# Graph layer on one core: count groups interleaved with visit groups, and one-hot waits taken from a register

### What is the reference?

```python
dst = jnp.minimum((2500 * uniform(...) ** 2.0).astype(int32), 19999)
_o = jnp.argsort(dst, stable=True); src = src[_o]; dst = dst[_o]
edge_type_8 = randint(..., (80000,), 0, 8)

def _L0_gnn_ref(x, src, dst, etypes, basis, comp, loop_weight, bias_param):
    W = jnp.einsum('rb,bio->rio', comp, basis)       # 8 relations, 4 bases
    H = jnp.einsum('ni,rio->nro', x, W)
    msg = H[src, etypes]
    agg = jax.ops.segment_sum(msg, dst, num_segments=N_NODES)
    return agg + x @ loop_weight + bias_param

x = x + _L0_gnn_ref(_layernorm(x), src, dst, edge_type_8, ...)
x = x + _L0_ffn_ref(_layernorm(x)[None], ...)[0]
x = x + _L1_gnn_ref(_layernorm(x), edge_index, ...)  # same edges: sums of rows by dst
x = x + _L1_ffn_ref(_layernorm(x)[None], ...)[0]
```

### Which lines change?

The count groups are no longer all done first. Count group 0 runs first; then visit group 1, count group 1, visit group 2, count group 2, and so on up to count group 4. VectorE, TensorE and ScalarE all follow this order. Count groups use banks 2 and 5 only (one pair in place of two), and visit groups 1 to 4 alternate between two bank pairs in place of three. Each half of the counts has a buffer of its own. `head_products` and `head_basis` move: the first product behind visit group 3 and count group 3, the second behind visit group 5. ScalarE hands out slots one group ahead in this stage, growing to the usual three. The counters of count pairs get registers of their own.

Apart from that, VectorE's wait for a free one-hot buffer is taken from a new register `freed`. It equals `made` at a group's first pair and at its first loop trip, and `made` + 2 at later trips: so the first loop trip waits for the use of the visits four back, where it waited for those two back; later trips wait as before. It costs one more register instruction per pair.

```diff
+HBANK = (2, 5)
@@ one-hots on VectorE
+            def psum_of(lane):
+                return (lane - 1) % 2 if lane < JT else (lane - JT + 2) % DEEP
...
-            for h in range(HGN):
+            def head_lane(h):
                 v = dve.value_load(visit[0:1, h:h + 1], min_val=VISIT_MIN, max_val=VISIT_MAX)
...
                     head_hots(h, c)
-            dve.reg_mov(made, 0)
+
+            head_lane(0)
             dve.wait_ge(weight_ok, SETS)
 
             def hots(g, col, deep, base):
-                n = dve.snap(made, min_val=0, max_val=NGRP * PAD)
-                behind = base + 1
+                n = dve.snap(freed, min_val=0, max_val=RING + NGRP * PAD)
                 for u in range(2):
                     c = bass.ds(col + u, 1)
-                    dve.wait_ge(key_used, n + (u + behind))
+                    dve.wait_ge(key_used, n + (u + 1))
...
-                    dve.wait_ge(used, n + (u + behind + RING - KBUF))
+                    dve.wait_ge(used, n + (u + 1 + RING - KBUF))
...
                 dve.reg_add(made, made, 2)
+                dve.reg_add(freed, made, base)
...
+                dve.reg_mov(freed, made)
                 hots(g, first, deep, 0)
                 with dve.Fori(first + 2, end, 2) as c:
                     hots(g, c, deep, 2)
...
                     hot_lane(0, 0, lane, (lane - FG) % DEEP, words[lane % JT])
-                    if lane - FG < HBN:
-                        head_counts(lane - FG)
+                    if lane < HGN:
+                        head_lane(lane)
+                    if 0 <= lane - JT + 1 < HBN:
+                        head_counts(lane - JT + 1)
@@ slots and evictions on ScalarE
-            for h in range(HGN):
-                head_evict(h)
...
-            feed_rest()
-            for g in range(FG + 1, FG + AHEAD):
-                feed_most(g)
-                if g < FG + AHEAD - 1:
+            head_evict(0)
...
+            for lane in range(FG, HEAD):
+                if lane <= JT + 1:
                     feed_rest()
-            for lane in range(FG, HEAD):
-                evictions(0, 0, lane, (lane - FG) % DEEP)
+                    feed_most(lane + 1)
+                if lane == JT + 1:
+                    head_bases(HBN - 1)
+                turned_and_evicted(0, 0, lane, psum_of(lane))
+                if lane < HGN:
+                    head_evict(lane)
+                if lane == JT - 2:
+                    head_rows(0)
+                if lane == JT - 1:
+                    head_bases(0)
+                if lane == JT:
+                    head_rows(1)
+                if lane == JT + 1 or lane > JT + 2:
+                    feed_rest()
+                    feed_most(lane + min(AHEAD, lane - JT + 1))
...
@@ TensorE
-            for h in range(HGN):
+            def head_group(h):
...
-                if h >= 2:
-                    pe.wait_ge(head_ev, 2 * (h - 1))
+                if h:
+                    pe.wait_ge(head_ev, 2 * h)
                 head_visits(h, True)
                 with pe.Fori(2, visits, 2):
                     head_visits(h)
...
-            pe.wait_ge(head_ev, 2 * HGN)
-            pe.wait_ge(xn_ok, 2)
-            pe.reg_mov(summed, 0)
...
+            head_group(0)
...
             for lane in range(HEAD):
                 if lane % JT == 0:
                     words = tile_words(pe, lane)
                 if lane >= FG:
-                    group(0, 0, lane, (lane - FG) % DEEP, words[lane % JT])
-                    if lane - FG < 2 * HBN:
-                        (head_products, head_basis)[(lane - FG) % 2]((lane - FG) // 2)
+                    group(0, 0, lane, psum_of(lane), psum_of(lane - 1), words[lane % JT])
+                if FG <= lane < HGN:
+                    head_group(lane)
+                if lane == JT - 2:
+                    head_products(0)
+                if lane == JT - 1:
+                    head_basis(0)
+                if lane == JT:
+                    head_products(1)
```

More of the change, by code:

```diff
@@ L187, in gnn_ffn_kernel @@
         strips = adj.anew().take(NT * NH).rearrange("p (s n) -> p s n", s=NT)
-        HEAD_AT, ROW_AT = FG * GP // 2 + 1, NH - ROW
-        STAGE, COUNT_AT = HEAD_AT, ROW_AT - 2 * HBW * R
+        ROW_AT = NH - ROW
+        STAGE, COUNT_AT = JT * GP // 2 + 1, ROW_AT - sum(HW) * R
         def stage(first, count, words, parts=P, at=0):
@@ L202, in gnn_ffn_kernel @@
         rows_out16 = adj.anew().take(NT * NH, TP, BF16).rearrange("p (s n) -> p s n", s=NT)[:, :, 2 * ROW_AT:2 * NH]
-        count_of = [strips[0:TP, :, COUNT_AT + i * HBW * R:COUNT_AT + (i + 1) * HBW * R] for i in range(2)]
+        count_of = [strips[0:TP, :, COUNT_AT + i * HBW * R:COUNT_AT + i * HBW * R + w * R] for i, w in enumerate(HW)]
         strips_i = adj.anew().take(NT * NH, P, I32).rearrange("p (s n) -> p s n", s=NT)
@@ L769, in _ @@
                                             ALU.is_equal).then_inc(rel_ok, 1)
-            made = dve.alloc_register("made")
+            made, head_made, freed = (dve.alloc_register(n) for n in ("made", "head_made", "freed"))
             dve.reg_mov(made, 0)
+            dve.reg_mov(head_made, 0)
             dve.wait_ge(consts, 18)
@@ L777, in head_hots @@
             def head_hots(h, col):
-                n = dve.snap(made, min_val=0, max_val=NGRP * PAD)
+                n = dve.snap(head_made, min_val=0, max_val=NGRP * PAD)
                 at = dve.snap(n % 4 * 2, min_val=0, max_val=6)
@@ L787, in head_hots @@
                                             ALU.subtract, ALU.is_equal).then_inc(head_key, 1)
-                dve.reg_add(made, made, 1)
+                dve.reg_add(head_made, head_made, 1)
             def head_counts(b):
@@ L792, in head_counts @@
                 with nc.allow_low_precision(reason="whole numbers of at most 254, tested by the row sums of the evictions"):
-                    nc.vector.tensor_reduce(AT[:, :, b * HBW:b * HBW + HW[b]], count_of[b % 2][:, :, 0:HW[b] * R].rearrange("p t (n r) -> p t n r", r=R),
+                    nc.vector.tensor_reduce(AT[:, :, b * HBW:b * HBW + HW[b]], count_of[b].rearrange("p t (n r) -> p t n r", r=R),
                                             AX, ALU.add).then_inc(head_red, 1)
-            for h in range(HGN):
+            def head_lane(h):
                 v = dve.value_load(visit[0:1, h:h + 1], min_val=VISIT_MIN, max_val=VISIT_MAX)
@@ L1243, in evict_turned, with turned_and_evicted @@
                                      ACT.Copy).then_inc(zt_ev, 1)
-            def evictions(at, tile, lane, deep):
+            def turned_and_evicted(at, tile, lane, deep):
                 if isinstance(tile, int) and lane == FG:
@@ L1252, in evictions @@
                 evict(at, tile, lane, deep)
-                if isinstance(tile, int) and lane - FG < 2 * HBN:
-                    (head_rows, head_bases)[(lane - FG) % 2]((lane - FG) // 2)
+            def evictions(at, tile, lane, deep):
+                turned_and_evicted(at, tile, lane, deep)
                 feed_rest()
@@ L1267, in head_evict @@
                     col = 2 * h + i
-                    nc.scalar.activation(count_of[b % 2][:, i * NT // 2:(i + 1) * NT // 2, slot_at:slot_at + HGP * R],
-                                         bank[2 * (h % 2) + i][0:TP, 0:HK2].rearrange("p (t n) -> p t n", n=HGP * R), ACT.Copy,
+                    nc.scalar.activation(count_of[b][:, i * NT // 2:(i + 1) * NT // 2, slot_at:slot_at + HGP * R],
+                                         bank[HBANK[i]][0:TP, 0:HK2].rearrange("p (t n) -> p t n", n=HGP * R), ACT.Copy,
                                          accum_out=over[:, over_col(col):over_col(col) + 1]).then_inc(head_ev, 1)
@@ L1280, in head_bases @@
                                          bank[7][:, D + k * QS * NB:D + k * QS * NB + HW[b] * NB].rearrange("p (n b) -> p b n", b=NB), ACT.Copy).then_inc(hs_ev, 1)
-            for h in range(HGN):
-                head_evict(h)
[L1284 to L1287, removed]
-            feed_rest()
-            for g in range(FG + 1, FG + AHEAD):
-                feed_most(g)
-                if g < FG + AHEAD - 1:
-                    feed_rest()
-            for lane in range(FG, HEAD):
-                evictions(0, 0, lane, (lane - FG) % DEEP)
+            head_evict(0)
+            act.wait_ge(x0_t, 1)
+            nc.scalar.activation(sums[0][:, :, NB, :], bank[6][:, 2 * P:2 * P + KD * TP].rearrange("p (k n) -> p k n", k=KD),
+                                 ACT.Copy).then_inc(xn_ok, 1)
+            for lane in range(FG, HEAD):
+                if lane <= JT + 1:
+                    feed_rest()
+                    feed_most(lane + 1)
[13 more added lines that the diff above has]
+                    feed_most(lane + min(AHEAD, lane - JT + 1))
+                if lane == JT + 2:
+                    for ahead in (2, 3):
+                        feed_rest()
+                        feed_most(lane + ahead)
             with act.Fori(0, BODIES) as i:
```

(41 more changed lines are left out.)

### What did one profiled run look like?

The page is one execution under the profiler, slowest core; times in us unless marked ns, Lnnn a source line. Parts: engine busy times, 40 slices in busy tenths (PEclk is TensorE's granted clock), DMA queues, the critical chain, the costliest instruction groups (busy, mean ns, idle before and its releaser), DMA issues.

```text
span 1631.6 us, 33378 instructions
## 1 busy us (share of the span) xinstructions
PE 1353.9 (83%) x5731; PEld 808.1 (50%) x5732; DVE 854.3 (52%) x2548; ACT 422.1 (26%) x1310; POOL 605.3 (37%) x651
## 2 busy tenths in 40 slices
PE   2768877887898889979898169894999789997998
PEld 1535444454555556655565037554444454445555
DVE  8665665666666566656564379715500340013765
ACT  2311222222233333323333031120200330014433
POOL 3215777777777676665665510000000000000000
PEclk7599999999999999989999599997999999999999
DMA  3413444444444444433333500001000000001000
GB/s 90 132 37 92 129 131 131 130 132 130 131 130 132 115 123 120 111 110 89 110 103 97 92 1 1 1 0 31 1 0 0 0 0 0 0 0 52 13 25 25
DMA packets 44123, 112.13 MB, mean 69 GB/s; under 512 B 11570, under 2 KB 24761, under 8 KB 44013
## 3 DMA queue, kind: packets, MB, share of 16 engines
q0 software_dynamic: 28224, 94.76, 21.4%
q1 hardware_dynamic: 15789, 16.15, 3.5%
HBM read 105.11 MB, written 5.76 MB: 68 GB/s over the span
## 4 chain that ended last, share of the span: by engine, by line
PE 45%; issue 30%; DVE 9%; DMA 7%; POOL 3%; DVEq 2%; ACTq 2%; ACT 1%; POOLq 0%; SPq 0%
PE bank L1547 14%; PE bank L1542 8%; DMA mid<-h_table,slots 6%; PE bank L1573 4%; PE bank L1813 3%; PE bank L1696 3%; POOL mid L508 2%; DVE low L900 2%; PE bank L1607 2%; DVE low L897 2%; PE bank L1686 2%; PE bank L1794 1%; PE bank L1619 1%; PE bank L1848 1%; DVE stats L594 1%
## 5 line engine op out<-in xcount | busy, mean ns | idle before, releaser
L508 POOL DMA_INDIRECT mid<-h_table,slots x578 | 555.2, 960 | 306.0 <-ACT slots L1198 174.8
L1547 PE MATMUL bank<-mid,rows 128*100 x1424 | 441.7, 393 | 0.2
L812 DVE TENSOR_SCALAR mid<-rows,low 128x500 bf16<-128x500 uint16 x712 | 262.9, 369 | 268.9 <-PE bank L1542 164.4
L1542 PE MATMUL bank<-mid 128*128 128x500 bf16 x712 | 276.8, 389 | 112.8 <-SPq L404 74.7
L1547 PEld LDWEIGHTS bank<-mid,rows 128*100 128x100 f32 x1424 | 227.8, 172 | 94.7 <-issue 42.3
L1767 PE MATMUL bank<-adj,mid 125*128 (+1 forms) x1200 | 257.2, 376 | 10.4 <-DVE mid L980 9.8
L814 DVE SCALAR_TENSOR_TENSOR rows<-node_no,dst_of,low 128x100 f32 (+1 forms) x712 | 227.9, 320 | 31.9 <-PE bank L1547 13.2
L1198 ACT ACTIVATE slots<-src_of (+1 forms) x578 | 118.3, 205 | 364.8 <-PE bank L1547 289.4
L1767 PEld LDWEIGHTS bank<-adj,mid 125*128 (+1 forms) x1200 | 116.7, 97 | 150.3 <-DVE mid L980 10.1
L1542 PEld LDWEIGHTS bank<-mid 128*128 x712 | 70.3, 99 | 212.5 <-issue 183.7
L491 POOL TENSOR_TENSOR rstd<-veps,half 125x4 f32 (+1 forms) x20 | 20.2, 1012 | 323.3 <-DVE veps L602 323.3
(11 more groups left out here) (295 smaller groups left out, 1462.5 us busy)
## 6 DMA issues: line engine op xcount, KB each, us to landing
mid<-h_table,slots POOLq DMA_INDIRECT x578, 2.9
h_table<-adj SPq DMA_DIRECT2D x5, 560.0 KB
X<-in_x SPq DMA_DIRECT2D x5, 448.0 KB
out_dram<-X SPq DMA_DIRECT2D x5, 448.0 KB
mid<-in_L_ffn_w SPq DMA_DIRECT2D x2, 1024.0 KB
rows<-in_L_gnn_basis SPq DMA_DIRECT2D x1, 1024.0 KB
adj<-in_L_ffn_eW SPq DMA_DIRECT2D x1, 512.0 KB
adj<-in_L_ffn_eb SPq DMA_DIRECT2D x1, 500.0 KB
```

What stands on the lines that cost most here:

```text
L508: pool.indirect_dma_start(ring[:, u, :], None, h_table, bass.IndirectOffsetOnAxis(slots[:, u:u + 1], 0)).then_inc(gathered[u], 16)
L812: nc.vector.tensor_scalar(hot_key[:, base + u, :], key_win[:, deep, :], key_of[:, c], None, ALU.is_equal).then_inc(key_hot, 1)
L1542: mm(bank[deep][:, 0:KEYS], ring_bytes[:, bass.ds(at[u] + 4 * D, 2 * P)].bitcast(BF16), hot_key[:, base + u, :], start=new and u == 0, sto ...
L1547: mm(bank[3 + deep][0:BW, 0:D], hot_rel[:, base + u, :], ring_bytes[:, bass.ds(at[u], 4 * D)].bitcast(F32), start=new and u == 0, stop=Tru ...
```

### How fast was the old version?

| | before |
|---|---|
| median of 3 runs | 1638.15 us |
| lowest, highest | 1630.84, 1638.91 us |
| the profiled execution's own time | 1633.32 us |
| its span in the profile | 1631.6 us |
| TensorE busy | 1353.9 us (83%) |
| VectorE busy | 854.3 us (52%) |
| GpSimd busy | 605.3 us (37%), of which L508, the gathers: 555.2 us in 578, mean 960 ns |
| ScalarE busy | 422.1 us (26%) |

### Faster or slower?

The edit saved 1.6% of the run time.

| | before | after |
|---|---|---|
| median of the runs | 1638.14 us (4) | 1610.99 us (4) |
| lowest, highest | 1630.84, 1638.91 us | 1606.15, 1614.83 us |
| the profiled execution's own time | 1633.32 us | 1606.15 us |
| its span in the profile | 1631.6 us | 1604.5 us |

The ratio is 0.9842, 95% interval 0.9814 to 0.9869: 1.6% faster, 27 us of the medians.

What follows compares the result with a forecast made beforehand. The prediction took GpSimd's gathers to set the pace: 41 us idle less 5 and 8 us gives 28 us, plus 0 to 3 us for the four-back wait; likeliest 1610 us, range 1598 to 1624 us.

Steps and rivals of the forecast that it cites:

- Gathers pace the visits, and GpSimd stands idle some 41 us during the counts: GpSimd issues a gather per 1.2 us from 140 us on; before, about 41 us idle while only counts run.
- 5 us until the first slot is free after the change: At GpSimd's restart near 98 us: about 5 us given back from the 41 us until a slot is free.
- 8 us in which the ring is full later: Estimated 8 us given back while TensorE is in a count group or one of two products of 8.7 us.
- The ring is full because TensorE is away and there are only 17 slots: Reason given for the 8 us: TensorE is in counts or products while the ring holds only 17 slots.
- The whole stage behind moves forward with the gathers: The next stage is paced by the same gathers, so the whole 28 us should carry to the end.
- The four-back wait is worth 0 to 3 us: VectorE's one-hot buffer wait: 0 to 3 us, as TensorE's 18 one-hot waits, 23.8 us, are long at group starts.
- The strongest way to be slower: Visit/count hand-overs: six or seven more cost some 50 us against the 41, giving 1648 us; chance of slower 0.04.

Runs made afterwards that it cites:

- The count cut: Count groups 1 to 4 cut to one pair of visits each: kernel before 1610.46 us (ratio 0.9849), kernel after 1596.23 us (ratio to before 0.976).

### Why was the prediction right in its total and wrong in its split?

The forecast was 1610 us (1598 to 1624), and the kernel took 1610.99 us. The total came out right by luck: two terms were off by about the same amount in opposite directions. Work moved under the gathers cost 20 us where 8 us were given, and the four-back wait gained about 8 to 12 us where 0 to 3 us were given.

**The main cause** is that GpSimd's gathers, which set the pace of the visit groups, no longer stand still while the edges of group 0 are counted. Between two gathers GpSimd stood still for 41.7 us before, because no ring slot came free while only counts ran, and for 26.8 us after. With the new order of count and visit groups alone, the kernel took 1621.4 us against 1638.4 us (ratio 0.9908, 0.9873 to 0.9943, 15 us by the ratio), and every visit group from the tenth on came 11 to 16 us earlier. The second cause is the four-back wait: alone it gave 1627.7 us (ratio 0.9949, 0.9928 to 0.9969), nearly all of it in the last half of the groups. Its lead, the time by which the one-hots of a visit group end earlier than in the kernel before, is 1.5 us at group 45 and 13.3 us at group 99.

Point by point:

- *Gathers pace the visits, and GpSimd stands idle some 41 us during the counts, all of it on the path.* Right. The trace has 41.7 us, in two pieces: 37.0 us up to 128.7 us and 4.7 us up to 134.3 us. When count groups 1 to 4 were cut to one pair each in the kernel before, the idle time fell by 24.5 us to 17.2 us and the time by 25 us (by the ratio). That the last 17 us are on the path was not tested.
- *5 us until the first slot is free after the change.* Nearly: 6.8 us.
- *8 us in which the ring is full later.* This term failed. It measured 20.0 us, in three places: beside the first product (7.8 and 0.8 us), behind count group 4 (2.0 and 1.4 us), beside the second product (7.3 and 0.8 us). The forecast named the cause, counts and products of 8.7 us with 17 slots, but its 8 us had no working. A gather is issued every 1.25 us. When visit group 3 ended, at about 168.9 us, only seven handed-out slots were still to be gathered, and GpSimd was done with them at 178.5 us; the count group and the product that follow kept TensorE from using any slot until 184.6 us. Products cut to a fifth in the kernel after (part of the sum left out) gave 1601.4 us, 9.6 us less, with 4.4 us of the 20.0 left. The same cut in the kernel before gave a ratio of 0.9995 (0.9975 to 1.0016). So the change put on the path a cost that had been free: it gains 35 us at the first visit group and gives 20 of them back by the seventh.
- *The ring is full because TensorE is away and there are only 17 slots.* True of the larger part. Part of the 20 us is ScalarE's own order: it hands out slots one group ahead and first waits for the end of the count group or product. ScalarE at the end of the first product, in the kernel after:

```profile
184.81 0.38 ACT L1285 ACTIVATE low<-bank 120x256 f32<-120x256 f32 x1 [7.71 <-PE bank L1648]
185.29 0.20 ACT L1208 ACTIVATE slots<-src_of  x1
187.00 0.20 ACT L1208 ACTIVATE slots<-src_of  x1 [1.51 <-PE bank L1572]
```

  The slot handed out at 185.29 us was free since visit group 3 had ended. A slot can be handed out when the visit 17 back has been used; by a count of the visits used at each such instruction, one slot lay free in this way here, two behind count group 4 and three beside the second product. That is at most some 7 us of gathers at 1.25 us each, an estimate that no kernel here tests.
- *The whole stage behind moves forward with the gathers.* Right. With the order alone the lead is 15.2 us at group 45 and 15.6 us at group 99.
- *The four-back wait is worth 0 to 3 us, as TensorE waits for one-hots only 18 times, for 23.8 us, mostly at VectorE's group starts.* Wrong: about 8 us by the ratio (5 to 12), 10.7 us by the medians. The long ones of these waits do stand at the first visit of a group, as forecast (nine of 1.7 to 2.8 us). The step that failed was to take the listed waits of TensorE for all that it loses. A visit's three matmuls show 0.38, 0.39 and 0.39 us of busy time each, yet the visits follow each other in 0.64 us: the records overlap. A visit that comes 0.3 us late, a step of 0.95 us in place of 0.64, hardly shows in the list: between 620 and 860 us the step to the fifth visit was over 0.8 us in 25 of the 27 groups that have one, and only three of these 25 have a listed wait before it. The four-back wait alone brought the mean of that step from 0.94 to 0.79 us. The listed waits for one-hots even rose, from 23.8 to 39.8 us, in the faster kernel. The Trainium skill warns of busy time as a measure of how close a kernel is to the roofline, in "Perfetto Trace Analysis", in its opening note: "matmul busy time (the `TensorMatrix` row) is a bad metric, because matmuls are pipelined". This case agrees: from 140 to 583 us of the kernel before TensorE was busy for 366.5 of 443 us (83%), in a stretch paced by gathers. In "TensorE: Matmul & The Clock Gate", section "Single matmul latency", the Trainium skill gives (398 + N) / 2.4 ns for one bf16 matmul of N columns on the full array at full clock, an estimate of 374 ns for the 500 columns here; the timeline has 0.37 to 0.38 us, the latency of one matmul and not its share of the engine.
- *Why only late?* From group 7 to about group 40 GpSimd has no gap over 0.6 us in its gathers, and what VectorE gains is waited away on the next gather; with the wait alone the lead is within 2.4 us of nothing up to there. Later groups have fewer visits (28 in group 1, six or four from group 34 on) to a fixed share of other work, and gathers hold TensorE up less: its listed waits for them are 61.4 us from 140 to 583 us of the kernel before and 13.4 us from 583 to 905 us. That TensorE sets the pace there is read from this and was not tested by itself.
- *The strongest way to be slower: six or seven more hand-overs of some 7.6 us each.* It did not come. The hand-over in the kernel before was itself read too long: TensorE stood idle for 4.9 us there, not 7.6, as its first visit starts where the 3.8 us of issue end. In the kernel after TensorE waits 1.3 to 1.4 us at each change from visits to counts, for VectorE's first one-hots of counts. From counts to visits it waits 3.2 us at the first change, 0.7 us at the next two, nothing behind the first product and 3.1 us behind count group 4.

**What stays open.** Why the short products gave 9.6 us when their lead at group 45 was 11.2 us and 15.6 us of gaps went; the growth of the lead in later groups is smaller there (8.4 us against 11.8 us), but single profiles scatter by about 3 us. The count cut shows that with less counting the products beside it find the ring emptier (8.5 us of waits for slots behind 160 us in place of 23.3), so counts and products share the 20 us and can't be given parts of it that add up. Whether a product in smaller pieces between the visits, or slots handed out further ahead, would win back any of this was not tried.

### What carries over to other kernels?

When an engine that sets the pace stands still because its buffer is full, moving other work under it gains the idle time less what the moved work makes it stand still later: add up each block of moved work against the time in which what is empty of the buffer runs full, here at most 17 slots at 1.25 us, and look whether the engine that hands out the slots waits for the moved work itself. Work that was free in the old order, as the two products were, can be on the path in the new one, so test its worth in both. And for short delays on a pipelined engine read the distance between the starts of its instructions, not its listed idle time.

### What was not expected of the hardware?

At the hand-over from counts to visits the granted clock of TensorE fell, although it had stood still for only a few microseconds. The kernel before, four stretches:

```profile
120.00:126.50 6.50, 4.40 (x19) 2.16 (x18) 2.17 (x7) 1.35 (x5) 0.00 (x0) 1.00 0.00 0
126.50:131.60 5.10, 0.25 (x3) 0.13 (x1) 0.00 (x0) 1.17 (x5) 0.95 (x1) 0.67 0.12 32
131.60:134.40 2.80, 2.74 (x7) 1.70 (x8) 1.03 (x3) 0.20 (x1) 0.05 (x1) 0.50 0.00 0
134.40:138.00 3.60, 3.54 (x15) 2.05 (x15) 2.68 (x9) 1.01 (x5) 2.90 (x3) 0.90 0.35 91
```

TensorE was busy for 0.25 us of the 5.10 us to 131.60, and in the next 2.80 us the granted clock was 0.50, that is 1.2 GHz. The first visits start at 131.66, 132.90 and 134.18 us, 1.24 and 1.28 us apart, where 0.64 us is the step at 2.4 GHz. The fourth visit, at 135.28 us, came 1.7 us later than at 0.64 us a step. The kernel after has the low clock too: 0.53 from 97.5 to 101.0 us and 0.62 from 206.0 to 210.5 us, both behind a stop of 3 us. From 80 to 240 us it has no less of it than the kernel before: the stretches of 20 us that are not at 1.00 have 0.91 and 0.83 before, and 0.94, 0.97, 0.83 and 0.91 after. So the gain does not come from the clock there.
